# First-turn attention scores from plain fp32 products over 32 rows with zeroed rows, in an attention and spline feed-forward layer

## What was changed

For turn 0 alone, q and k stay fp32 and are no longer split, gathered by DMA or stacked. WQK gets two more blocks whose columns hold a pair of neighbouring heads in alternate rows of a group of 32; ScalarE and VectorE each copy the product into `QD` while multiplying it by a column of zeros and ones (two new columns of ID), which zeroes the rows of the other head. The score products of turn 0 take 32 rows of `QD` per head in fp32, in row groups 64 apart; the maxima, with ones, go by DMA into one zeroed row of each group. Turn 1 is computed as before, but `QKS` has one turn only, and GpSimd fills half as much. WQK loads twice the bytes. The order of the steps on all engines is another one; the list of TensorE has four `heat` steps in place of six, and no `pace` steps (waits without work).

```diff
@@ -235,45 +235,43 @@
 
 ORDER = {
     "sync": """
-        x.0.0 ident.0.0 x.0.1 wqk.0.0 mask.0.0 x.1.0 x.1.1 wqk.0.1 points.0.0 rows.0.0 over.0.0 qk_rows.0.0 points.0.1
-        qk_rows.0.1 over.0.1 over_down.0.1 qk_rows.1.0 wv.0.0 maxima.0.0 qk_rows.1.1 turned.0.0 over_down.0.0
-        maxima.0.1 wo.0.0 permute.0.0 maxima.1.0 permute.0.1 permute.0.2 permute.0.3 maxima.1.1 y.0.0 y.0.1 y.1.0
-        y.1.1""",
+        x.0.0 x.0.1 ident.0.0 x.1.0 x.1.1 wqk.0.2 wqk.0.3 points.0.0 rows.0.0 wv.0.0 over.0.0 wqk.0.0 mask.0.0
+        points.0.1 turned.0.0 wo.0.0 over.0.1 wqk.0.1 qk_rows.1.0 maxima.0.0 qk_rows.1.1 over_down.0.1 over_down.0.0
+        maxima.0.1 permute.0.0 maxima.1.0 permute.0.1 permute.0.2 maxima.1.1 permute.0.3 y.0.0 y.0.1 y.1.0 y.1.1""",
...
     "tensor": """
-        turn1.0.0 heat.0.0 qk.0.0 qk.0.1 pieces.0.0 jumps.0.0 turn1.1.0 qk.1.0 scores1.0.0 qk.1.1 scores1.0.1 heat.0.1
-        scores1.0.2 jumps.0.1 scores1.0.3 pieces.0.1 scores1.0.4 maxima.0.0 scores1.0.5 scores1.0.6 heat.0.2 jumps.0.2
-        pieces.0.2 scores1.0.7 scores2.0.0 scores2.0.1 scores2.0.2 v.0.0 scores2.0.3 scores1.1.0 maxima.0.1 jumps.0.3
-        scores1.1.1 scores1.1.2 pieces.0.3 scores1.1.3 scores1.1.4 av.0.0 scores1.1.5 maxima.1.0 jumps.0.4 scores2.0.4
-        pieces.0.4 scores2.0.5 scores1.1.6 av.0.1 scores2.0.6 av.0.2 scores1.1.7 scores2.0.7 v.1.0 scores2.1.0
-        pace.0.0 av.0.3 scores2.1.1 scores2.1.2 maxima.1.1 scores2.1.3 wo.0.0 heat.0.4 heat.0.5 heat.0.6 av.1.0
-        scores2.1.4 scores2.1.5 av.1.1 turn2.0.0 scores2.1.6 scores2.1.7 av.1.2 moments.0.0 av.1.3 moments.0.1
-        gate.0.0 up.0.0 wo.1.0 gate.0.1 gate.0.2 up.0.1 up.0.2 up.0.3 turn2.1.0 gate.0.3 down.0.0 moments.1.0 pace.0.1
-        moments.1.1 down.0.1 pace.0.2 gate.1.0 up.1.0 gate.1.1 down.0.2 up.1.1 gate.1.2 up.1.2 gate.1.3 down.0.3
-        up.1.3 down.1.0 down.1.1 down.1.2 pace.0.3 down.1.3""",
+        turn1.0.0 heat.0.0 qk.0.0 qk.0.1 jumps.0.0 pieces.0.0 v.0.0 scores1.0.0 turn1.1.0 scores1.0.1 scores1.0.2
+        qk.1.0 jumps.0.1 scores1.0.3 scores1.0.4 pieces.0.1 scores1.0.5 scores1.0.6 maxima.0.0 qk.1.1 jumps.0.2
+        scores1.0.7 pieces.0.2 scores2.0.0 v.1.0 maxima.0.1 scores1.1.0 scores2.0.1 heat.0.2 scores2.0.2 scores2.0.3
+        jumps.0.3 scores1.1.1 pieces.0.3 scores1.1.2 scores2.0.4 av.0.0 scores1.1.3 av.0.1 scores1.1.4 maxima.1.0
+        scores1.1.5 pieces.0.4 scores1.1.6 scores2.0.5 jumps.0.4 scores2.0.6 scores2.0.7 scores2.1.0 scores1.1.7
+        av.0.2 av.0.3 scores2.1.1 scores2.1.2 maxima.1.1 heat.0.3 scores2.1.3 wo.0.0 scores2.1.4 scores2.1.5 av.1.0
+        av.1.1 turn2.0.0 scores2.1.6 scores2.1.7 av.1.2 moments.0.0 av.1.3 gate.0.0 up.0.0 gate.0.1 up.0.1 up.0.2
+        gate.0.2 wo.1.0 moments.0.1 down.0.0 down.0.1 turn2.1.0 heat.0.1 gate.0.3 moments.1.0 up.0.3 moments.1.1
+        gate.1.0 up.1.0 up.1.1 gate.1.1 gate.1.2 up.1.2 gate.1.3 down.0.2 down.0.3 up.1.3 down.1.0 down.1.1 down.1.2
+        down.1.3""",
 }
 
...
@@ -358,14 +356,18 @@
                         for name, w in (("ST", [6]), ("MV", [2]), ("VE", []), ("RSTD", [])))
         HALF = sb("HALF", [128, TT])
         ZT = per_turn("ZT", [128, KB, S])
-        QKS = sb("QKS", [128, TURNS, NP, 2, S], F32R)
+        QKS = sb("QKS", [128, 1, NP, 2, S], F32R)
         QK = sb("QK", [128, 2, 4, S], F32R)
+
+
...
+        MTD = sb("MTD", [NP, 2, 2, S])
...
 
+        def direct(t, n):
+            return t == 0
+
+        def rows_of_group(n, a):
+            r = 64 * a + 32 * (n % 2)
+            return slice(r, r + 32)
+
+        def maxima_of(t, n, it):
+            if direct(t, n):
+                return M[:, t, n // HP, it, :, :].rearrange("p a (c b) -> p a c b", b=2).rearrange("p a c b -> p (a c) b").rearrange(
+                    "p (e a) b -> p e a b", e=2)[:, n % HP // 2, :, n % 2]
+            return M[:, t, n // HP, it, :, n % HP]
+
         def halves(ap):
...
@@ -526,10 +541,10 @@
                 elif what == "qk_rows":
 
                     sp.wait_ge(qk_high, nth("qk", t, n))
-                    sp.wait_ge(cleared, 2 * t + 2)
+                    sp.wait_ge(cleared, 2)
 
                     def stack(k, parts):
-                        sp.dma_start(QKS[k:128:4, t, n * HP:(n + 1) * HP, :, :].bitcast(F32),
+                        sp.dma_start(QKS[k:128:4, 0, n * HP:(n + 1) * HP, :, :].bitcast(F32),
                                      QK[:, n, parts, :].bitcast(F32)).then_inc(qk_loaded[t][n], DMA)
 
@@ -539,9 +554,14 @@
                 elif what == "maxima":
 
                     sp.wait_ge(mt_done, nth("maxima", t, n))
-                    for a in range(2):
+                    if direct(t, n * HP):
+
+                        sp.wait_ge(ones_filled, 1)
+                        for e in range(2):
+                            sp.dma_start(QD[1 - e:128:32, n, e, :, :], MTD[HP * e:HP * e + HP, n, :, :]).then_inc(m_loaded[t][n], DMA)
+                    for a in range(0 if direct(t, n * HP) else 2):
                         r = STACK * a + STACK - 1
-                        sp.dma_start(QKS[r:r + 1, t, n * HP:(n + 1) * HP, 0, :].bitcast(F32),
+                        sp.dma_start(QKS[r:r + 1, 0, n * HP:(n + 1) * HP, 0, :].bitcast(F32),
                                      MT[n][t][a * HP:(a + 1) * HP, :].bitcast(F32)).then_inc(m_loaded[t][n], DMA)
                 elif what == "y":
...
@@ -554,6 +574,8 @@
         def _(pool):
             nc.gpsimd.memset(HALF[:], -0.5).then_inc(half_filled, 1)
             pool.wait_ge(half_filled, 1)
+
+            nc.gpsimd.memset(MTD[:, :, 1, :], 1.0).then_inc(ones_filled, 1)
 
             for what, t, n in tokens("gpsimd"):
...
@@ -624,8 +646,10 @@
                     copy(ZT[t][:], halves(bank(what, t, n))).then_inc(zt_done, 1)
                 elif what == "qk":
                     act.wait_ge(qk_made, nth("qk", t, n))
-                    if t:
-                        act.wait_ge(qk_loaded[t - 1][n], N_QK)
+                    if direct(t, n * HP):
+                        act.wait_ge(ident_loaded, DMA)
+                        nc.scalar.activation(QD[:, n, 0, :, :], halves(bank(what, t, n)), ACT.Copy, scale=ID[:, 128:129]).then_inc(qk_high, 1)
+                        continue
                     copy(QK[:, n, 0:4:2, :], halves(bank(what, t, n))).then_inc(qk_high, 1)
                 elif what == "v":
...
                          bank(what, t, n).rearrange("p (h c) -> p h c", c=DH)).then_inc(v_done, 1)
                 elif what == "maxima":
                     act.wait_ge(mt_made, nth("maxima", t, n))
-                    copy(MT[n][t][:], bank(what, t, n)[0:NP, 0:S]).then_inc(mt_done, 1)
+                    if direct(t, n * HP):
+                        act.wait_ge(ones_filled, 1)
+                        copy(MTD[:, n, 0, :], bank(what, t, n)[0:NP, 0:S]).then_inc(mt_done, 1)
+                    else:
+                        copy(MT[n][t][:], bank(what, t, n)[0:NP, 0:S]).then_inc(mt_done, 1)
                 elif what == "scores2":
...
@@ -727,11 +755,14 @@
                            ALU.mult).then_inc(norm_done[norm], 1)
                 elif what == "qk":
                     dve.wait_ge(qk_high, nth("qk", t, n))
+                    if direct(t, n * HP):
+                        ts(QD[:, n, 1, :, :], halves(bank(what, t, n)), ID[:, 129:130], None, ALU.mult).then_inc(qk_low, 1)
+                        continue
                     low(QK[:, n, 1:4:2, :], halves(bank(what, t, n)), QK[:, n, 0:4:2, :]).then_inc(qk_low, 1)
                 elif what == "scores1":
                     dve.wait_ge(s1_made, nth("scores1", t, n))
                     for it, cols in ((0, slice(0, W0)), (1, slice(W0, W0 + S))):
-                        i = nc.vector.tensor_reduce(out=M[:, t, n // HP, it, :, n % HP],
+                        i = nc.vector.tensor_reduce(out=maxima_of(t, n, it),
                                                     in_=pair(what, t, n)[:, :, cols], axis=AX.X, op=ALU.max, negate=True)
                     i.then_inc(max_done, 1)
...
@@ -811,9 +842,6 @@
                     until_empty((what, t, n))
                     for i in range(6 if what == "warm" else 3):
                         mm(bk[:, 0:S], HEAT[:, 0:128], HEAT[:], start=True, stop=True)
-                elif what == "pace":
-
-                    pe.wait_ge(*((x_loaded[0][0], DMA), (x_loaded[0][1], DMA), (mean_done[0], 1), (rstd_done[0], 1))[n])
                 elif what in TWINS:
                     part = TWINS.index(what)
@@ -830,11 +858,12 @@
                     turn_rows(bk, Z[t], 0, t, zt_made)
                 elif what == "qk":
                     pe.wait_ge(zt_done, nth("turn1", t, 0))
-                    pe.wait_ge(wqk_loaded[n], DMA)
+                    m = n + 2 if direct(t, n * HP) else n
+                    pe.wait_ge(wqk_loaded[m], DMA)
                     until_empty((what, t, n))
                     for j in range(2):
                         for k in range(KB):
```

(84 more changed lines are left out.)

## What the kernel has to compute

```python
x = x + attn(layernorm(x), wq, wk, wv, wo)      # x: (16, 256, 256) fp32
x = x + ffn(layernorm(x), gate_cp, up_cp, down_cp)
# attn:
q, k, v = [(x @ w.T).reshape(b, s, 16, 16) for w in (wq, wk, wv)]
scores = einsum('bihd,bjhd->bhij', q, k) * 16 ** -0.5
scores = where(j - i > 16, -inf, scores)
out = einsum('bhij,bjhd->bihd', softmax(scores), v).reshape(b, s, 256) @ wo.T
# ffn: gate_w, up_w (1024 x 256), down_w (256 x 1024) = Catmull-Rom interpolation of control points
inter = silu(x @ gate_w.T) * (x @ up_w.T);  out = inter @ down_w.T
```

## The kernel as it stood

| | us |
|---|---|
| time, median of 3 runs | 101.67 (99.71 to 103.2) |
| the profiled execution's own time | 100.64 |
| span of its slowest core (5), the profile's | 98.9 |
| spans of the eight cores | 95.8 to 98.9 |
| TensorE matmuls busy (PE) | 85.0 |
| weight loads (PEld) | 64.3 |
| VectorE / ScalarE / GpSimd busy | 53.4 / 44.1 / 55.1 |

### Its profile

The page is one execution under the profiler, slowest core; times in us unless marked ns, Lnnn a source line. Parts: engine busy times, 40 slices in busy tenths (PEclk is TensorE's granted clock), DMA queues, the critical chain, the costliest instruction groups (busy, mean ns, idle before and its releaser), DMA issues.

```text
span 98.9 us, 1876 instructions; the slowest of 8 cores (95.8 to 98.9 us)
## 1 busy us (share of the span) xinstructions
PE 85.0 (86%) x682; PEld 64.3 (65%) x682; DVE 53.4 (54%) x117; ACT 44.1 (45%) x75; POOL 55.1 (56%) x74
## 2 busy tenths in 40 slices
PE   0009996999799799999979989999999999999990
PEld 0006863765466577555447657566998999999980
DVE  4143370395984700689598464677877734042521
ACT  5002118504440373745365383897747662445100
POOL 7820205996688036859479383478087768553100
PEclk9999999999965557999999999999999999999999
DMA  1799736599944990031300795000000000000032
GB/s 53 91 173 325 170 113 216 165 389 290 343 172 143 258 263 31 0 109 34 82 0 3 142 125 64 0 0 7 0 0 0 0 0 7 0 0 0 7 137 69
DMA packets 7416, 9.84 MB, mean 99 GB/s; under 512 B 720, under 2 KB 5552, under 8 KB 7408
## 3 DMA queue, kind: packets, MB, share of 16 engines
q1 hardware_dynamic: 7408, 9.73, 36.8%
HBM read 4.98 MB, written 0.52 MB: 56 GB/s over the span
## 4 chain that ended last, share of the span: by engine, by line
PE 67%; DMA 11%; ACT 6%; DVE 5%; issue 3%; POOL 2%; SPq 2%; DVEq 0%; ACTq 0%
PE banks L823 9%; PE banks L797 7%; PE banks L883 5%; DMA QKS<-QK 5%; PE banks L837 5%; PE banks L788 4%; PE banks L854 4%; PE banks L874 4%; PE banks L790 4%; PE banks L789 4%; PE banks L918 4%; PE banks L917 4%; PE banks L916 4%; DMA X<-x 4%; PE banks L858 4%
## 5 line engine op out<-in xcount | busy, mean ns | idle before, releaser
L734 DVE TENSOR_REDUCE M<-banks 128x2 f32<-128x288 f32 (+1 forms) x32 | 16.5, 567 | 9.0 <-PE banks L858 8.9
L643 ACT ACTIVATE P<-banks 128x800 f32<-128x800 f32 x16 | 12.9, 834 | 10.8 <-PE banks L874 10.7
L573 POOL TENSOR_SCALAR_AFFINE_SELECT P<-P 128x224 f32<-128x224 f32 (+1 forms) x32 | 12.2, 409 | 8.7 <-ACT P L643 8.7
L478 POOL TENSOR_TENSOR IN<-GU,IN 128x512 fp32r<-128x512 f32 x7 | 9.1, 1302 | 9.4 <-ACT IN L595 9.4
L823 PE MATMUL banks<-TAPS,ROWS 32*128 32x384 f32 (+2 forms) x40 | 10.0, 597 | 0.4 <-DVE QK L679 0.4
L781 PE MATMUL banks<-ID,Z 128*128 128x128 f32 x16 | 3.3, 331 | 7.5 <-DVE Z L726 7.5
L837 PE MATMUL banks<-ZT,WQK 128*128 128x256 f32 x32 | 8.4, 416 | 0.9 <-ACT ZT L595 0.9
L916 PE MATMUL banks<-Y,WGUh 128*128 128x256 f32 x32 | 9.2, 288 | 0.0
L788 PE MATMUL banks<-WD,IN 128*128 128x256 f32 x32 | 9.1, 286 | 0.0
L764 DVE TENSOR_TENSOR GU<-GU,banks 128x512 f32<-128x512 f32 x8 | 5.4, 683 | 6.9 <-PE banks L918 5.6
L790 PE MATMUL banks<-WD,IN 128*128 128x256 f32 x32 | 9.0, 282 | 0.0
(11 more groups left out here) (68 smaller groups left out, 183.1 us busy)
## 6 DMA issues: line engine op xcount, KB each, us to landing
QKS<-QK SPq DMA_DIRECT2D x12, 256.0 KB, 3.9
OVERD<-over_down SPq DMA_DIRECT2D x2, 512.0 KB, 6.0
WP<-W SPq DMA_DIRECT2D x8, 128.0 KB, 4.3
TAPS<-points SPq DMA_DIRECT2D x1, 640.0 KB, 5.6
X<-x SPq DMA_DIRECT2D x4, 128.0 KB, 4.6
WQK<-wqk SPq DMA_DIRECT2D x2, 256.0 KB, 6.5
out<-X SPq DMA_DIRECT2D x4, 128.0 KB, 1.8
TAPS<-points SPq DMA_DIRECT2D x1, 384.0 KB, 8.0
```

What stands on the lines that cost most here:

```text
L643: nc.scalar.activation(P[:, g % 2, 2 * (n % 2):2 * (n % 2) + 2, :], pair(what, t, n)[:, :, 0:SW], ACT.Exp, scale=SCALE).then_inc(exp_done, 1)
L734: i = nc.vector.tensor_reduce(out=M[:, t, n // HP, it, :, n % HP], in_=pair(what, t, n)[:, :, cols], axis=AX.X, op=ALU.max, negate=True)
```

## Timing with the edit

The kernel now needs 3.3% more time.

The changed kernel takes 103.76 us (median of 5 runs, 103.28 to 104.15), the kernel before 100.94 us on the same chips (median of 5). The ratio is 1.033, with a 95% interval of 1.025 to 1.042: slower. The profiled execution took 103.76 us; the spans of its cores are 99.4 to 102.0 us, on average 101.08 us, against 97.11 us before.

A forecast was written before the change was run, and what follows sets the result against it. The prediction took TensorE to bound the kernel where the change acts. From 101.67 us it added 7.2 (products) and took off 1.0 (heat steps), 1.5 (earlier start) and 2.5 (clock): 103.9, stated as 103.5 us, range 100.0 to 106.5.

The forecast's parts named there:

- The term for the products (7.2 us): Turn-0 scores on TensorE: fp32 takes 0.45 us more per pair of heads, 16 times, adding 7.2 us.
- 0.4 us taken off at the end: Sum of 103.9 us stated as 103.5 us, since some products may slip into waits for VectorE.
- The term for the clock (2.5 us): Slowest core: a steadier flow may avoid part of core 5's 0.57 clock from 27 to 34 us, gaining 2.5 us.
- The term for the heat steps (1.0 us gained): TensorE: two heat steps removed, about 0.64 us each, less at full clock, together 1.0 us gained.
- The term for the earlier start (1.5 us gained): Turn 0: without the gather, first scores start some 6 us earlier, mostly filling TensorE's remaining idle time; 1.5 us gained.
- The step that the doubled WQK load fits ahead of its use: WQK load: although doubled, it should arrive ahead of its use; no time was counted for it.

## Review

### Why the prediction was right, and which of its steps missed

The prediction was 103.5 us, with slower by over 2% as the likeliest of the three outcomes (0.47); the time was 103.76 us, the ratio 1.033. The direction and its main cause were right. Several terms of the sum were not, their errors cancelled, and that the number came within 0.3 us is luck. The forecast lay only 1.8% above the 101.67 us that it started from; measured beside the changed kernel, the kernel before took 100.94 us, so the rise was 2.8 us and not 1.8 us.

**The main cause.** The fp32 products of turn 0 hold TensorE longer than the stacked fp32r products. A pair of heads takes 0.88 us where the stacked form takes 0.38 us, 16 times, in a stretch in which TensorE was already busy 43.3 of 46.3 us. Measured at full clock, from the first product with WQK to the first output projection, the stretch takes 46.3 us with stacked rows and about 50.5 us with fp32, whether the steps stand in the new order (50.48 us on average) or in the old one (50.5 to 51.5 us). With the same 32 rows in a single fp32r pass, which is less exact, one core that kept its full clock took 45.5 us; in another execution with that single pass, the core that kept its clock (0.997) had a span of 95.5 us, where those of the changed kernel are 99.4 to 102.0 us. The fp32 passes themselves are thus what lengthens it.

**The term for the products (7.2 us) was mis-sized as time.** It said that the products of each pair of heads would take 0.83 us instead of 0.38 us, and the sum counted all of it, but for 0.4 us taken off at the end. They took a little longer, 0.88 us, which makes 8.0 us; but TensorE's busy time in the stretch rose by 5.1 us (43.30 to 48.43 us on core 3), and the stretch by 4.2 to 4.6 us at full clock. A part fell into idle time, which shrank from 3.01 to 2.43 us. Another ran beside the spline products: of the two shown here, by the kernel, one takes rows 0 to 31 of the array and one rows 32 to 63, and the pair of heads takes rows 32 to 63 and 96 to 127, so that only rows 32 to 63 are wanted by both. The timeline of the changed kernel on core 3 (start us, us, line) shows both interleaved:

```profile
22.91 0.59 PE L851 MATMUL banks<-TAPS,ROWS 32*128 32x384 f32 x2
22.98 0.69 PE L889 MATMUL banks<-QD 32*128 32x256 f32 x2
23.34 0.49 PE L851 MATMUL banks<-TAPS,ROWS 32*128 32x384 f32 x2
23.67 0.83 PE L889 MATMUL banks<-QD 32*128 32x256 f32 x6
24.44 0.38 PE L893 MATMUL banks<-MASK 128*128 128x128 bf16 x4
```

From 22.91 to 24.44 us, 1.53 us, both the two spline products and the products of a pair of heads are done, which alone take 0.91 and 0.88 us. The Trainium skill, TensorEngine Tiling (Array Packing), section Key Properties, says that tiles of the array operate independently and can load weights and multiply in parallel; these rows agree. How much of the remaining difference came from this was not separated; 0.65 us of it on core 3 are the first projections, whose 16 instructions took 5.96 us before and 5.31 us after, and 4.5 to 6.0 us from core to core in the two kernels.

**The term for the clock (2.5 us) was near in size, but its reason failed.** The step said that a steadier flow would avoid part of the low clock on the slowest core. Before, the granted clock was 0.982 or 0.983 on six cores and 0.948 on core 5; after, 0.996 or more on all. The stretch up to the output projection had taken 46.31 us on the one core with a clock of 0.999, 47.62 us on average and 49.25 us on core 5. So the clock gives back 1.3 us on average and 2.9 us on the core that had been slowest. The flow is not what does it: with one pass in place of the fp32 passes, in the same new order and without the gather, the clock was 0.965 to 0.983, on average 0.974 where it had been 0.980 before, and the kernel gained only 2.3 us (101.44 us). With the fp32 products in the old order it was 0.983 to 1.000. It is the fp32 work that holds the clock up. With one pass and the old order from the first output projection on, the same spline products (four instructions) took 1.13 us on core 0 at full clock and 2.07 us on core 6. There the granted clock was 1.00 up to 46 us and 0.50 from 47 to 55 us, behind waits of 1.13 and 1.51 us; TensorE had waited for nothing longer since its first projection. Timeline of core 6:

```profile
44.77 0.46 PE L891 MATMUL banks<-QKS 63*128 63x256 f32 x4 [1.51 <-ACT P L673]
...
46.53 2.07 PE L853 MATMUL banks<-TAPS,ROWS 32*128 32x512 f32 x4
```

The Trainium skill, TensorE: Matmul & The Clock Gate, Part 1, says that idle time of TensorE throttles its clock to half and activity releases it. The rows agree in the half (1.00 and 0.50) and in the waits ahead of the fall.

**The term for the heat steps (1.0 us gained) was wrong.** Their time came back as a wait. Before, three of them stood between the first output projection and the second transposes (`turn2`), 1.15 us on core 0; after, none does, and TensorE waits there for VectorE's normalized rows. On core 0 `turn2` starts 5.42 us after the projection before and 5.32 us after the change. Timeline of core 0, before, then after:

```profile
59.04 1.15 PE L813 MATMUL banks<-HEAT 128*128 128x256 bf16 x9
```

```profile
63.37 0.85 PE L812 MATMUL banks<-ID,Z 128*128 128x128 f32 x4 [1.01 <-DVE Z L754]
```

**The term for the earlier start (1.5 us gained) was too large, and its step was wrong.** It said that the first scores could start some 6 us earlier. They started 1.9 us earlier (17.60 against 19.48 us on average), because TensorE's list, and not the gather, had set their start. In both orders the first projection and eight spline instructions (1.56 us) stand ahead of them; then came turn 1's transposes and projection before (0.66 us, a wait of 0.87 us, 1.99 us), and the products of V (1.99 us) after. The gather on the chain before, 4.91 us from 18.51 us on core 5, is that of the second half of the heads, and held up ScalarE's copy for turn 1; the first scores started at 18.77 us, right behind the product ahead of them:

```profile
16.75 1.99 PE L837 MATMUL banks<-ZT,WQK 128*128 128x256 f32 x8 [0.87 <-ACT ZT L595]
18.77 0.45 PE L854 MATMUL banks<-QKS 63*128 63x256 f32 x4
```

TensorE was busy either way, so mainly the earlier first projection counts, 0.66 us on average, and on the slowest core not even that.

**The step that the doubled WQK load fits ahead of its use missed on two cores.** After the change the first projection waited 0.81 us for this load on core 5 and 2.02 us on core 6, the slowest, which thus started at 9.44 us, where it had started at 9.33 us before. Timeline of core 6 after:

```profile
9.44 6.02 PE L866 MATMUL banks<-ZT,WQK 128*128 128x256 f32 x16 [2.02 <-DMA WQK<-wqk]
```

No core waits for it in the kernel before, nor with the new scores in the old order, which load as many bytes of WQK. There the first block of WQK stands ahead of turn 1's inputs in the DMA queue, so the doubled bytes alone are not the cause.

**What the sum did not have: the order of the last part.** From the first output projection to the end the cores take 42.13 us on average instead of 40.38 us, +1.75 us. TensorE is busy as long as before (37.08 and 36.98 us on core 0) with two heat steps less to do, and idle 4.97 us instead of 3.31 us, the last addition and store included; the clock was 1.00 in both. On core 0 all of the loss lies behind the second transposes: from their start to the end it took 36.63 us instead of 34.97 us. With the old order of this part put back, and all else as changed, it took 40.4 to 40.6 us on every core, and the median time was 1.8 us lower. It doesn't depend on the scores: in the new order it was 42.08 us with one pass and 41.90 to 42.11 us with the stacked scores of before, and with fp32 scores in the old order 40.45 to 40.50 us. Behind the second transposes, TensorE's waits that the timeline of core 0 names add to 0.99 us after the change and to 0.46 us before, and one heat step now stands there:

```profile
67.31 0.88 PE L921 MATMUL banks<-P,V 128*32 128x256 f32 x16 [0.48 <-POOL P L595]
...
75.22 0.39 PE L819 MATMUL banks<-WD,IN 128*128 128x256 f32 x1 [0.27 <-POOL IN L493]
...
78.61 0.49 PE L844 MATMUL banks<-HEAT 128*128 128x256 bf16 x3
...
82.81 0.39 PE L954 MATMUL banks<-Y,WGUh 128*128 128x256 f32 x1 [0.24 <-DVE Y L707]
```

Which of the moved steps causes how much was not tried, but for one: moving the last transfer of the down weights ahead of the maxima in the DMA queue gained nothing (104.14 us).

**The sum as measured**, in means over the eight cores: -0.66 us (earlier start), +2.86 us (fp32 products at +4.2 us, less the 1.3 us of the clock), +1.75 us (order of the last part), together +3.95 us, against +3.97 us between the mean spans. The time is that of the slowest core, and from core 5 before to core 6 after the same parts are +0.13 us, +1.35 us (fp32 products at +4.29 us, less the 2.94 us of core 5's clock) and +1.62 us, together 3.10 us, where the two profiled executions differ by 3.12 us. There the sum of the prediction had 7.2 us for the products, 2.5 us for the clock, 1.0 us for the heat steps and 1.5 us for the earlier start, and nothing for the last part.

### What to carry to other kernels

Cost a change on a full TensorE from rows of the same form, but take what runs beside other row groups off the sum, and look at the granted clock of the cores on both sides: work taken off TensorE can lower the clock and come back as time, and work added can hold it up. Filler products that stand where TensorE would wait cost nothing, so their removal gains nothing: here the step behind three of them started 5.42 us after a mark with them and 5.32 us without. When a change comes with a new order, mark points with the same work between them on TensorE's timeline; a part that the change doesn't touch may still have grown.

### What was not expected of the hardware

- In one execution of one program (one pass, and the old order of the last part) the spans of the cores were 93.6 us at a granted clock of 1.000, 95.6 us at 0.982, 96.3 to 98.2 us at 0.965 and 100.9 us at 0.932: a difference of 7.3 us in which no instruction differs.
- The rise of TensorE's busy time is not only work: in the same kernel and stretch it was busy 40.99 us on core 0 (clock 1.00) and 47.37 us on core 6 (0.87).
- The first 16 instructions with WQK took 4.49 to 6.02 us, later ones 1.99 us for eight, though the clock column of the stretch from 8 to 20 us reads 1.00 throughout.
